# Routed experts in blocks: ten places for a block's rows instead of four, loads alone on SyncE's queue, stores on ScalarE's

### Which function is being tuned?

```python
combine = (jax.nn.one_hot(tki, E, dtype=tkw.dtype) * tkw[..., None]).sum(1)
g = jax.nn.silu(jnp.einsum('th,eih->tei', h, w_gate))
u = jnp.einsum('th,eih->tei', h, w_up)
routed = jnp.einsum('tei,ehi->th', g * u * combine[:, :, None], w_down)
```

### What does the change do?

The ring of places for a block's rows grows from four to ten; the first four of them are in the tile `x`, which is free by then, and the other six in `xb`. SP's loop issues only loads. The stores are issued by ScalarE: in the turn of block b it waits for the eviction of block b - 1 and issues its store, between its copy of the hidden transpose and its Silu. The number of places for results (RY, four) stays.

```diff
-        RX, RT, RH, RY, RG = 4, 3, 3, 4, 8
+        RX, RT, RH, RY, RG = 10, 3, 3, 4, 8
...
-            m["xb"] = sb2("g_xb", [P, RX, DM])
+            m["xb"] = sb2("g_xb", [P, RX - NI, DM])
...
+        def x_block(b):
+
+            r = b % RX
+            return x[:, r, :] if r < NI else MG["xb"][:, r - NI, :]
...
             for b in range(RX):
                 load(b)
-            for b in range(NBLOCK):
-                if b + RX < NBLOCK:
-                    load(b + RX)
-                sp.wait_ge(g("y_up"), b + 1)
-                sp.dma_start(block_out[b * P:(b + 1) * P, :], m["y"][:, b % RY, :]).then_inc(g(f"y_out{b % RY}"), 16)
+            for b in range(RX, NBLOCK):
+                load(b)
...
+            def stored(b):
+                act.wait_ge(g("y_up"), b + 1)
+                act.dma_start(block_out[b * P:(b + 1) * P, :], m["y"][:, b % RY, :]).then_inc(g(f"y_out{b % RY}"), 16)
+
             for b in range(-AHEAD_T, NBLOCK):
                 t, u = b + AHEAD_T, b + AHEAD_U
...
                     nc.scalar.activation(m["hT"][:, b % 2, :], ps[:, 4 + b % 2, 0:P], ACT.Copy).then_inc(g("ht_up"), 1)
+                if b >= 1:
+                    stored(b - 1)
                 if 0 <= u < NBLOCK:
...
                     nc.scalar.activation(m["si"][:, u % 2, :], ps[:, 2 + u % 2, 0:P], ACT.Silu).then_inc(g("silu"), 1)
+            stored(NBLOCK - 1)
```

More of the change, by code:

```diff
@@ L1396, in load @@
                 first = sp.value_load(table[b % P:b % P + 1, 1, b // P:b // P + 1], min_val=0, max_val=NE * ROOM // P - 1)
-                sp.dma_start(m["xb"][:, b % RX, :], by_block[bass.ds(first, 1), :, :].rearrange("o p d -> p (o d)")).then_inc(g(f"x_in{b % RX}"), 16)
+                sp.dma_start(x_block(b), by_block[bass.ds(first, 1), :, :].rearrange("o p d -> p (o d)")).then_inc(g(f"x_in{b % RX}"), 16)
             for b in range(RX):
                 load(b)
-            for b in range(NBLOCK):
-                if b + RX < NBLOCK:
-                    load(b + RX)
-                sp.wait_ge(g("y_up"), b + 1)
-                sp.dma_start(block_out[b * P:(b + 1) * P, :], m["y"][:, b % RY, :]).then_inc(g(f"y_out{b % RY}"), 16)
+            for b in range(RX, NBLOCK):
+                load(b)
             for t in range(NT):
@@ L1431, in turn_x @@
                 for k in range(KD):
-                    last = nc.tensor.transpose(ps[:, b % 2, k * P:(k + 1) * P], m["xb"][:, b % RX, k * P:(k + 1) * P], ident[:, :])
+                    last = nc.tensor.transpose(ps[:, b % 2, k * P:(k + 1) * P], x_block(b)[:, k * P:(k + 1) * P], ident[:, :])
                 last.then_inc(g("xt_mm"), 1)
```

### What does the profiler show before the change?

One profiled execution on the slowest core, in us unless ns is written; L12 is line 12 of the kernel. 1 busy time (PEld: TensorE's weight loads), 2 busy tenths in 40 slices (PEclk: granted clock), 3 DMA queues, 4 the chain that ended last, 5 costly groups with the idle time before them and its releaser, 6 DMA issues.

```text
span 4245.6 us, 62126 instructions
## 1 busy us (share of the span) xinstructions
PE 3509.7 (83%) x21913; PEld 1692.2 (40%) x21913; DVE 2441.5 (58%) x6369; ACT 1806.4 (43%) x3597; POOL 392.3 (9%) x420
## 2 busy tenths in 40 slices
PE   5999899989998999899989998999899944666620
PEld 2352444343524443435244434352444323444410
DVE  5568576655685766556857675568566741111123
ACT  1756433627564336275643362756433601222200
POOL 0000010030000100300001003000010030000047
PEclk9999999999999999999999999999999977988965
DMA  5312013043120130431201304412013062222233
GB/s 176 123 42 53 18 31 60 1 161 129 42 53 18 30 61 1 161 128 41 54 18 30 60 1 158 132 40 55 18 29 61 1 242 90 79 76 79 77 97 110
DMA packets 188445, 300.69 MB, mean 71 GB/s; under 512 B 31540, under 2 KB 139956, under 8 KB 183220
## 3 DMA queue, kind: packets, MB, share of 16 engines
q1 hardware_dynamic: 175832, 262.93, 21.4%
q0 software_dynamic: 12288, 33.57, 2.5%
HBM read 158.09 MB, written 87.95 MB: 58 GB/s over the span
## 4 chain that ended last, share of the span: by engine, by line
PE 61%; DVE 18%; issue 4%; ACT 4%; DMA 4%; SPq 4%; POOL 3%; PEldq 1%; DVEq 0%; PEld 0%; POOLq 0%; ACTq 0%
PE ps L601 7%; PE ps L584 6%; PE ps L424 5%; DVE mx L767 4%; DMA g_xb<-slot_rows 4%; PE ps L528 4%; PE ps L1843 3%; POOL g_W L1420 3%; PE ps L1440 3%; PE ps L1740 3%; PE ps L589 2%; PE ps L1781 2%; PE ps L480 2%; PE ps L1764 2%; DVE ps L764 2%
## 5 line engine op out<-in xcount | busy, mean ns | idle before, releaser
L705 ACT ACTIVATE PT<-ps 128x512 f32<-128x512 f32 (+2 forms) x1280 | 644.6, 565 | 327.1 <-PE ps L589 175.5
L767 DVE TENSOR_REDUCE mx<-ps 128x1 f32<-128x512 f32 (+3 forms) x768 | 430.9, 618 | 77.2 <-PE ps L528 40.8
L584 PE MATMUL ps<-QS,KS 99*128 99x512 bf16 (+2 forms) x1280 | 419.0, 368 | 9.2 <-ACT PT L705 8.7
L528 PE MATMUL ps<-KS,QS 96*128 96x512 bf16 (+3 forms) x1280 | 391.9, 368 | 17.7 <-DVE mx L767 6.9
L764 DVE CUSTOM_DVE_ANT_0 ps<-ps,mneg 128x512 f32<-128x512 f32 x512 | 340.9, 719 | 83.3 <-PE ps L528 80.2
L601 PE MATMUL ps<-PT,VP 128*32 128x512 f32 (+3 forms) x2560 | 373.6, 575 | 0.0
L424 PE MATMUL ps<-mneg,identb 128*128 128x512 bf16 x1200 | 319.2, 393 | 30.4 <-DVE val L749 11.2
L1558 DVE TENSOR_TENSOR g_h<-g_si,ps 128x128 f32<-128x128 f32 x159 | 45.8, 288 | 488.6 <-ACT g_si L1492 488.6
L402 POOL TENSOR_TENSOR rstd<-mv,half 128x4 f32<-128x4 f32 x20 | 20.3, 1017 | 2733.2 <-DVE mv L369 2733.2
L584 PEld LDWEIGHTS ps<-QS,KS 99*128 99x128 bf16 x1280 | 108.5, 97 | 393.4 <-ACT PT L705 237.3
L1432 PE MATMUL ps<-ident,g_xb 128*128 128x128 f32 x318 | 72.7, 314 | 221.9 <-DMA g_xb<-slot_rows 221.8
(11 more groups left out here) (328 smaller groups left out, 6244.9 us busy)
## 6 DMA issues: line engine op xcount, KB each, us to landing
g_xb<-slot_rows SPq DMA_DIRECT2D x159, 128.0 KB, 2.0
block_out<-g_y SPq DMA_DIRECT2D x159, 128.0 KB, 1.7
scores<-a_fin SPq DMA_DIRECT2D x64, 256.0 KB
a_fin<-scores SPq DMA_DIRECT2D x32, 512.0 KB, 4.5
a_Y<-in_wA SPq DMA_DIRECT2D x5, 3072.0 KB, 13.1
KS<-KP SPq DMA_DIRECT2D x240, 64.0 KB, 2.3
scores<-a_fin SPq DMA_DIRECT2D x64, 192.0 KB
a_fin<-scores SPq DMA_DIRECT2D x12, 1024.0 KB, 8.1
```

Of the source, the lines that this page charges most:

```text
L528: last = nc.tensor.matmul(o, m["QS"][0:KR, h, i * P:(i + 1) * P], m["KS"][0:KR, h, f:f + w], start=True, stop=not c.causal)
L584: last = nc.tensor.matmul(o, m["KS"][0:KST, h, j * P:(j + 1) * P], m["QS"][0:KST, h, q0:S], start=True, stop=plain)
L705: nc.scalar.activation(m["PT"][:, mp % 2, j % 2, e, 0:w], ps[:, SLOTS + n % TURNED, 0:w], ACT.Exp, scale=HD ** -0.5).then_inc(g("exp"), 1)
L767: nc.vector.tensor_reduce(m["mx"][:, h % 2, i, f // BANK:f // BANK + 1], ps[:, k % SLOTS, 0:w], AX.X, ALU.max, negate=True).then_inc(g("sl ...
```

### How fast was the old version?

| What | Value |
|---|---|
| median of 3 runs | 4254.68 us (4249.94 to 4259.43) |
| the profiled execution's own time | 4247.35 us |
| its span | 4245.6 us |
| TensorE busy, of the span | 3509.7 us (83%) |
| VectorE, ScalarE, GpSimd busy | 2441.5, 1806.4, 392.3 us |
| from 3860 to 4060 us: TensorE, ScalarE, VectorE busy | 131.49, 48.69, 37.65 us of 200 |
| granted TensorE clock in that stretch, share of full speed | 0.90 |
| DMA share and rate in that stretch | 0.24, 78 GB/s |
| loads of a block's rows | 159 of 128.0 KB, 2.0 us to landing |
| stores of a block's result | 159 of 128.0 KB, 1.7 us to landing |

### What was expected?

TensorE was taken to starve for rows in the store-load loop: 159 blocks of 3.38 - 2.21 = 1.17 us are 186 us, less about 10. 4254.7 - 177 is about 4078 us, between 4052 and 4110.

### Faster or slower?

Change in run time: -5.4%.

The changed kernel took 4023.64 us (median of 8 runs, 4017.86 to 4026.57), the kernel before 4253.84 us beside it (8 runs, 4248.15 to 4259.43): a ratio of 0.946, with a 95% interval of 0.9449 to 0.947. That is 230 us less, where 177 were forecast, and 28 us under the lower end of the forecast range.

What follows compares the result with a forecast made beforehand.

Steps and rivals of the forecast that it cites:

- The main cause: Routed stage: a load waits for an older block's store, a loop closing once in two blocks; 3.38 us a block.
- The stores cost ScalarE nothing: On ScalarE the store's issue, 0.33 us on SP, fits the 1.01 us idle ahead of Silu; the move costs nothing.
- The way to a slower kernel: ScalarE in order: a waiting store or dear issue delays Silu; at 3.5 us, 19 us lost, 4274 us; chance 0.03.
- The free turn: Routed stage: a block without a wait, from one last product to the next, 2.21 us, shows what is left.
- The deduction for the clock: Routed stage: about 10 us taken off the gain, because stretches at a lower granted clock may stay.
- The mean of 3.38 us for a block: Routed stage before the change: 500 us over 148 blocks between 3560 and 4060 us, 3.38 us for one.

### Why was the prediction right in its mechanism and too low in its size?

**The main cause, right.** In the kernel before, a load of a block's rows could be issued only after an older block's result was evicted and stored, and this loop closed once in two blocks. The runs show it from both sides: with ten places alone and the stores left on SP the kernel took 4021.15 us, with the stores on ScalarE alone and four places left 4023.41, and with both, as changed, 4023.64, all against about 4254. So opening this loop is the cause of the 230 us. The number of turns over which it closes decides, not the queue: with the stores left on SP, three places gave 7.43 us for a block, four 3.34, five 2.13 and ten 1.89. Multiplied by the number of turns that the loop closes over (places less two), the first three are 7.4, 6.7 and 6.4 us; the granted clock from 3560 to 3840 us was 0.59, 0.92 and 1.00 in them. At ten places TensorE's own turn sets the pace.

**The stores cost ScalarE nothing, right.** An issue there takes 0.326 us and ScalarE still idles 0.42 to 0.94 us ahead of its Silu. The way to a slower kernel, a held-up ScalarE, did not happen. The Trainium skill says in DMA: Bandwidth & Descriptors, section "Issuing engines are not separate DMA queues", that transfers started by different engines run on the same 16 DMA engines and that several issuers save only the issue time. With ten places the runs agree: 4021.15 us with the stores on SP, 4023.64 with them on ScalarE. With four places they differ from it: there a second issuer was worth the whole 230 us (4023.41), because it took the wait for an eviction out of the program order of the loads.

**The free turn, mis-sized: this is the step that failed.** The forecast took 2.21 us, between two last products of the starved kernel with no wait recorded between them, for what is left of a turn when rows are always there. In the changed kernel it is 1.91 us: 0.30 x 159 = 48 us, more than the 28 us by which the time fell below the range. That turn was not free. In program order TensorE waits for the rows, transposes, and only then reads from a table which expert the block has. The timeline of the kernel before:

```profile
3903.61 0.33 SPq L1397 DMA_DIRECT2D g_xb<-slot_rows  x1
...
3905.17 0.41 PEld L1455 LDWEIGHTS ps<-g_W,g_hT 128*128 128x128 f32 x2
...
3905.65 0.31 PEld L1432 LDWEIGHTS ps<-ident,g_xb 128*128 128x128 f32 x2
...
3906.63 0.73 PEld L1440 LDWEIGHTS ps<-g_W,g_xT 128*128 128x128 f32 x4 [0.56 <-issue]
```

What that load took to land, and the records of TensorE's sequencer (PEldq) around it, from the views of the tile and of the lines (shortest/median/longest, us for the landing and ns for the others; first and last start). L1430 and L1448 are the semaphore waits ahead of the transposes of the rows and of the hidden rows, L1468 the table read:

```profile
DMA to landing us min/median/max: 2.0/2.0/2.0
...
L1430 PEldq EVENT_SEMAPHORE  x1: 51/51/51, 3904.8 to 3904.8; - x1
...
L1448 PEldq EVENT_SEMAPHORE  x1: 51/51/51, 3905.7 to 3905.7; - x1
...
L1468 PEldq TENSOR_LOAD <-table x1: 309/309/309, 3905.8 to 3905.8; - x1
```

The load was issued at 3903.61 and landed 2.0 us later, at 3905.6, just when TensorE's older work ran out (its last weight load ended at 3905.58). So no idle time is recorded for the engine, but its sequencer has no record from 3904.9 to 3905.7: it was held. The read began only then, at 3905.8, and the products followed 0.8 us later, at 3906.63. In the changed kernel two reads in a row:

```profile
L1471 PEldq TENSOR_LOAD <-table x1: 360/360/360, 3701.7 to 3701.7; - x1
...
L1471 PEldq TENSOR_LOAD <-table x1: 323/323/323, 3703.9 to 3703.9; - x1
```

The first begins while the previous gate and up products (3701.08 to 3702.21) still run, and the next ones, at 3702.97, find it done: this turn takes 1.62 us. The second begins later, and 0.17 us of it stay open ahead of the products at 3704.78: 2.07 us. What held the second back was not tested. That the gap is the read, with the address work behind it, is shown: with both left out (every block then uses expert 0), the kernel before has no idle time ahead of these products and takes 4172.82 us, and the changed kernel's turn falls from 1.91 to 1.62 us (3976.06 us in all). That rows which lie ready let the read hide behind older products is thus what the forecast did not count. The Trainium skill, Perfetto Trace Analysis, section "Sequencer-only Instruction (DRAIN, etc)", says that such an instruction's wait for its semaphore is not in its profiled time. Here, too, the hold shows only as a hole between two records of 0.05 us; in which instruction it lay, no run shows.

**The deduction for the clock, wrong by its 10 us.** The forecast kept 10 us back for stretches at a lower granted clock that might stay. None stayed between 3560 and 3840 us: the clock there was 1.00, after a mean of 0.90 from 3860 to 4060 us in the kernel before, where TensorE kept stopping for rows.

**The mean of 3.38 us for a block, a little high.** It left out the fast blocks at the start; over the whole stage it was 3.34, 6 us in all. Together: the forecast's sum without the deduction was 159 x (3.38 - 2.21) = 186 us; 186 + 48 - 6 = 228 us, against 226.8 in the stage and 230 in all.

### What carries over to other kernels?

When a load waits for a store in one engine's program order, write down the loop (eviction, store issue, load issue, landing, use) and count the turns over which it closes; either more turns of distance or another issuer for the store opens it, and doing both brings no more than one (here 4021 us with six more places, 4023 with the other issuer, 4024 with both). One more place brought 194 of the 230 us. And do not take a turn without a recorded wait from a starved stage as the price of a fed one: look for what the engine's sequencer does after its wait, and take the turn from a place where the input lay ready long before. Here the first blocks of the stage, whose rows had been loaded ahead, ran from one last product at 3542.64 to the next at 3544.47 us, 1.83 us; with it the sum is 159 x (3.38 - 1.83) = 246 us, nearer to the 230 measured than 186.

### What did the runs show of the hardware that was not expected?

A table read on TensorE's sequencer is not small beside its products: the read took 0.31 us in the kernel before and 0.48 in the changed one (medians), 0.15 us of register work followed, and some 0.8 us passed from the read's start to the first dependent weight load. Even with the rows always there, the read and the addresses worked out from it hold 0.29 us of each turn, some 48 us of the whole kernel (4023.64 to 3976.06).

The mean granted clock from 3560 to 3840 us was 0.59 with three places, 0.92 with four and 1.00 with five and with ten (stores on SP). It did not go by the wait for rows alone: without the table read, the kernel before waited longer for rows (111.0 us against 78.8 from 3560 to 3800 us) at a higher clock (0.96 against 0.92). With three places the gate and up products of a block took 2.07 us (from 3906.10 us on, granted clock 0.50), in the changed kernel 1.13 (from 3701.08 us on, granted clock 1.00), for the same work.
